# Two attention layers on one core: later stores, a joined border, halved splits, and extra identity transposes on TensorE

## The edit

The block that clears layer 0's semaphores is gone; GpSimd clears them in the queries stage of layer 1 instead. The last two groups of key norms are stored in the queries stage, behind its loads of the context, out of a tile `rT` that now outlives the seam. The split of x in the queries stage (both layers) is made in two halves, and TensorE waits for the second only at its 17th product. A helper lets TensorE transpose the identity `n` times into a PSUM tile that nobody reads any more; it is called at the end of both attention drains and inside them, at the start, at the end and behind the last chunk of the seam, and at the start of the queries stage of layer 1.

```diff
     def end_layer(self):
-        with self.nc.Block() as block:
-            @block.gpsimd
-            def _(pool):
-                for s in self.sems:
-                    pool.sem_clear(s)
-        self.layer.close()
+        spent = self.layer, self.sems
         self.layer, self.sems = ExitStack(), []
+        return spent
...
+def keep_turning(pe, out, ident, n):
+    for _ in range(n):
+        pe.transpose(out, ident[:], ident[:])
...
 def queries_phase(...)          # gpsimd, sync, tensor, scalar, vector
                         ahead.load_r(pool, r_in, 0, tile)
+                for s in spent:
+                    pool.sem_clear(s)
...
                 ahead.load_N(sp, ctxN_in[0])
+                if rms:
+                    for n in (GROUPS_K - 2, GROUPS_K - 1):
+                        store_r(sp, r_in.rearrange("(h b) k -> h (b k)", h=H), rT, n, r_stored)
...
                     sp.wait_ge(sc_moved, 16 * TILES_B)
+                    sp.wait_ge(r_stored, 16 * (CH - GK * (GROUPS_K - 2)))
...
+                if rms:
+                    keep_turning(pe, ps[:, 3, 0:128], ident, 9)
                 pe.wait_ge(xlo_s, 1)
                 for n in range(H):
                     query(n)
+                pe.wait_ge(xlo_s, 2)
...
-                act.activation(x_hi[:], xnT[:].rearrange("p c b q -> p c (b q)"), ACT.Copy).then_inc(xhi_s, 1)
+                for half in range(2):
+                    xs = slice(HALF * Q * half, HALF * Q * (half + 1))
+                    act.activation(x_hi[:, :, xs], xnT[:].rearrange("p c b q -> p c (b q)")[:, :, xs], ACT.Copy)\
+                       .then_inc(xhi_s, 1)
...
-                dve.wait_ge(xhi_s, 1)
-                dve.tensor_tensor(x_lo[:], xnT[:].rearrange("p c b q -> p c (b q)"), x_hi[:],
-                                  ALU.subtract).then_inc(xlo_s, 1)
+                for half in range(2):
+                    xs = slice(HALF * Q * half, HALF * Q * (half + 1))
+                    dve.wait_ge(xhi_s, half + 1)
+                    dve.tensor_tensor(x_lo[:, :, xs], xnT[:].rearrange("p c b q -> p c (b q)")[:, :, xs], x_hi[:, :, xs],
+                                      ALU.subtract).then_inc(xlo_s, 1)
...
 def attention_phase(...)        # tensor, drain
                     for u in range(TILES_B, TILES_B + 7):
                         route(TILES_B * (NB - 1) + u)
+                        if u == TILES_B + 1:
+                            pe.wait_ge(scores_taken, SLOTS_B * NB)
+                            keep_turning(pe, S_ps[0][:, 0:128], ident, 9)
                         rest(NB - 1, u)
+                    keep_turning(pe, S_ps[0][:, 0:128], ident, 6)
...
 def seam_phase(..., rT)         # sync, tensor
-                for n in range(BLOCKS_K - 4, GROUPS_K):
+                for n in range(BLOCKS_K - 4, GROUPS_K - 2):
                     store(n)
...
+                keep_turning(pe, r_ps[:, 0:128], ident, 10)
                 for i in range(CH + 9):
                     if i < CH:
                         chunk(i)
+                    if i == CH:
+                        pe.wait_ge(sq_s, M * CH)
+                        keep_turning(pe, ps[:, 0, 0:128], ident, 18)
...
                         if i == chain_at(n) + 8:
                             turn_r(n)
+                keep_turning(pe, ps[:, 0, 0:128], ident, 6)
```

More of the change, by code:

```diff
@@ L356, in queries_phase @@
 def queries_phase(k, tag, rms, xnT, A_hi, A_lo, ahead, qd, ctxT_in, ctxN_in, mask_in, r_in, Wq, ident, sc_d,
-                  sc_rows):
+                  sc_rows, spent, rT):
     nc = k.nc
@@ L367, in queries_phase @@
             sem(n) for n in ("wl", "wh", "mm_n", "sq", "red", "root", "chain"))
-        sc_turned, sc_taken, sc_stored, sc_moved, sc_zero = (
-            sem(n) for n in ("sc_turned", "sc_taken", "sc_stored", "sc_moved", "sc_zero"))
+        sc_turned, sc_taken, sc_stored, sc_moved, sc_zero, r_stored = (
+            sem(n) for n in ("sc_turned", "sc_taken", "sc_stored", "sc_moved", "sc_zero", "r_stored"))
     kept = ahead.kept
@@ L1387, in wait, with store_r, seam_phase @@
         sp.wait_ge(self.cleared, 16 * self.pieces)
-def seam_phase(k, X, xnT, ident, ready, A_hi, A_lo, Bw, weights, Wq, Wq_in, ctxT_in, r_out):
+def store_r(sp, r_out, rT, n, stored):
+    for i in range(GK * n, min(GK * (n + 1), CH)):
+        j, w = i - GK * n, keys_of(i)
+        sp.dma_start(r_out[:, 128 * i:128 * i + w], rT[H * j:H * (j + 1), n % 2, 0:w]).then_inc(stored, 16)
+def seam_phase(k, X, xnT, ident, ready, A_hi, A_lo, Bw, weights, Wq, Wq_in, ctxT_in, r_out, rT):
     nc = k.nc
@@ L1412, in seam_phase @@
         root, r, t = (k.sb(f"s_{n}", [128, 2, GK * H]) for n in ("root", "r", "t"))
-        rT = k.sb("s_rT", [128, 2, 128])
         fa, xn, u = k.sb("s_fa", [128, DC, D]), k.sb("s_xn", [128, NB, D]), k.sb("s_u", [128, 2, D])
@@ L1450, in store @@
                     sp.wait_ge(g_rows, n + 1)
[L1451 to L1455, removed]
+                    store_r(sp, r_out, rT, n, stored[n % 2])
                 for n in range(1, 4):
@@ L1471, in _ @@
                 for i in range(2):
-                    sp.wait_ge(stored[i], 16 * sum(group_cols(n) // H for n in range(i, GROUPS_K, 2)))
+                    sp.wait_ge(stored[i], 16 * sum(group_cols(n) // H for n in range(i, GROUPS_K - 2, 2)))
             @block.gpsimd
@@ L2130, in experts_phase, with attention_layer @@
     k.phase = k.whole
-def attention_layer(k, layer, X, xnT, ident, identR, part, a, scratch, following=None, ready=None, experts=None):
+def attention_layer(k, layer, X, xnT, ident, identR, part, a, scratch, following=None, ready=None, experts=None,
+                    first=None):
     nc = k.nc
@@ L2149, in attention_layer @@
             Wq = hold(made, "Wq", [128, DC * H * HD]) if rms else None
+            rT = hold(made, "rT", [128, 2, 128]) if rms else None
             with ExitStack() as early:
@@ L2156, in attention_layer @@
                     seam_phase(k, X, xnT, ident, ready, A_hi, A_lo, Bw, weights, Wq, a["Wq1"], a["ctxT"],
-                               r_rows.rearrange("(h b) k -> h (b k)", h=H))
+                               r_rows.rearrange("(h b) k -> h (b k)", h=H), rT)
                     spent.append(k.end_stage())
@@ L2172, in attention_layer @@
             queries_phase(k, f"{t}q", rms, xnT, A_hi, A_lo, ahead, qd, a["ctxT"], a["ctxN"], a["mask"], r_rows, Wq,
-                          ident, sc_d, sc_rows)
+                          ident, sc_d, sc_rows, first[1] if first else (), rT)
             spent.append(k.end_stage())
+            if first:
+                first[0].close()
         routing = load_shared = None
@@ L2213, in program @@
         attention_layer(k, 0, X, xnT, ident, identR, part, a, scratch, following=between)
-        k.end_layer()
-        attention_layer(k, 1, X, xnT, ident, identR, part, a, scratch, ready=between,
+        first = k.end_layer()
+        attention_layer(k, 1, X, xnT, ident, identR, part, a, scratch, ready=between, first=first,
                         experts=(token_rows, result_rows, out))
```

## The program it belongs to

```python
x = x + L0_xattn(layernorm(x), ctx, mask)      # x (8, 100, 256), ctx (8, 1444, 128), 16 heads of 128
x = x + L0_ffn(layernorm(x))                   # ternary weights
x = x + L1_xattn(layernorm(x), ctx)            # q = rmsnorm(x Wq, gq), k = rmsnorm(ctx Wk, gk)
x = x + L1_moe(layernorm(x))                   # 64 experts, top 6, 2 shared

attn = softmax(q @ k.T / sqrt(128)); out = (attn @ v) @ Wo
rmsnorm(t, g) = t * rsqrt(mean(t * t) + 1e-5) * g
```

## The kernel as it stood

| what | value |
|---|---|
| time, median of 3 executions | 2124.58 us |
| time of the profiled execution | 2114.19 us |
| its span | 2112.4 us |
| PE busy | 1984.2 us (94%) |
| DVE busy | 1524.8 us (72%) |
| ACT busy | 1310.8 us (62%) |
| POOL busy | 472.8 us (22%) |
| mean granted TensorE clock | 0.978 |

### Profiler output for the unedited kernel

One profiled execution on the slowest core, in us unless ns is written; L12 is line 12 of the kernel. 1 busy time (PEld: TensorE's weight loads), 2 busy tenths in 40 slices (PEclk: granted clock), 3 DMA queues, 4 the chain that ended last, 5 costly groups with the idle time before them and its releaser, 6 DMA issues. The chain is left out here.

```text
span 2112.4 us, 36268 instructions
## 1 busy us (share of the span) xinstructions
PE 1984.2 (94%) x10882; PEld 1696.3 (80%) x10882; DVE 1524.8 (72%) x4585; ACT 1310.8 (62%) x3164; POOL 472.8 (22%) x767
## 2 busy tenths in 40 slices
PE   6899999999999899999699999999999998999992
PEld 5799899889889677888577888898888886677762
DVE  4587887887787498877548788888788784555555
ACT  3676777777777487888347787777777773222220
POOL 0000000000000277776002113223223122233331
PEclk9999999999999899999899999999999999999996
DMA  5454144144230210010417555465455441899995
GB/s 175 164 206 183 45 189 183 54 180 183 65 151 1 109 63 23 24 56 4 135 49 195 146 153 155 142 162 154 132 153 167 111 120 35 259 312 314 316 292 176
DMA packets 131636, 302.89 MB, mean 143 GB/s; under 512 B 19467, under 2 KB 77195, under 8 KB 122635
## 3 DMA queue, kind: packets, MB, share of 16 engines
q1 hardware_dynamic: 105626, 208.67, 29.9%
q0 software_dynamic: 25840, 92.15, 15.6%
HBM read 208.77 MB, written 91.97 MB: 142 GB/s over the span
## 5 line engine op out<-in xcount | busy, mean ns | idle before, releaser
L877 DVE TENSOR_TENSOR l_e_lo<-l_T,l_e_hi 128x512 fp32r<-128x512 f32 (+3 forms) x624 | 369.6, 620 | 226.7 <-ACT l_e_hi L1013 226.4
L1013 ACT ACTIVATE l_e_hi<-l_T 128x512 fp32r<-128x512 f32 (+1 forms) x624 | 317.6, 582 | 296.0 <-PE l_T L710 295.9
L710 PE MATMUL l_T<-ident,l_E 128*128 128x128 f32 (+1 forms) x2496 | 300.5, 269 | 6.7 <-DVE l_e_lo L877 5.9
L1005 ACT ACTIVATE l_E<-l_E,l_negm 128x512 f32<-128x512 f32 (+1 forms) x416 | 298.2, 729 | 9.8 <-DVE l_negm L861 9.6
L710 PEld LDWEIGHTS l_T<-ident,l_E 128*128 128x128 f32 (+1 forms) x2496 | 274.4, 140 | 23.8 <-issue 13.2
L690 PE MATMUL l_S<-l_ctxT_hi,l_q_hi 128*128 128x512 f32 (+3 forms) x624 | 262.9, 421 | 6.2 <-DVE l_mx L855 3.5
L737 PE MATMUL l_O<-l_e_hi,l_ctxN_hi 128*128 128x384 f32 (+1 forms) x704 | 253.9, 361 | 2.7 <-DVE xnT L904 2.7
L739 PE MATMUL l_O<-l_e_hi,l_ctxN_lo 128*128 128x384 f32 (+1 forms) x704 | 244.7, 348 | 0.0
L738 PE MATMUL l_O<-l_e_lo,l_ctxN_hi 128*128 128x384 f32 (+1 forms) x704 | 244.3, 347 | 0.0
L1605 ACT ACTIVATE s_sq<-s_ps 128x512 f32<-128x512 f32 (+1 forms) x364 | 215.5, 598 | 40.9 <-PE s_ps L1518 15.6
L692 PE MATMUL l_S<-l_ctxT_hi,l_q_lo 128*128 128x512 f32 (+3 forms) x624 | 237.5, 381 | 0.0
(11 more groups left out here) (298 smaller groups left out, 4098.4 us busy)
## 6 DMA issues: line engine op xcount, KB each, us to landing
token_rows<-zero SPq DMA_DIRECT2D x56, 1024.0 KB
ex_wgu<-in_wgu SPq DMA_DIRECT2D x101, 352.0 KB
ex_wd<-in_wd SPq DMA_DIRECT2D x101, 192.0 KB
l_side<-r_rows POOLq DMA_DIRECT2D x32, 564.1 KB, 4.3
ex_rows<-token_rows SPq DMA_DIRECT2D x101, 128.5 KB, 6.0
l_ctxT_raw<-in_ctxT SPq DMA_DIRECT2D x16, 722.0 KB, 6.9
l_ctxN_raw<-in_ctxN SPq DMA_DIRECT2D x16, 704.0 KB
l_q_raw<-q_rows SPq DMA_DIRECT2D x42, 192.0 KB, 4.9
```

The costliest lines, as they stand in the source:

```text
L710: ins = pe.transpose(T_ps[c][0:w, 128 * j:128 * j + rows], E[0:rows, buffer_of(b, t), lo:lo + w], ident[0:rows, 0:rows])
L877: dve.tensor_tensor(e_lo[:, TB * c:TB * c + n, at:at + rows], T_ps[c][:, 0:128 * n].rearrange("p (j q) -> p j q", j=n)[:, :, 0:rows], e_hi ...
L1005: act.activation(E[0:rows, buffer_of(b, t), lo:lo + w], said, ACT.Exp, bias=negm[0:rows, t:t + 1], accum_out=den[0:rows, kk, c:c + 1]).the ...
L1013: act.activation(e_hi[:, TB * c:TB * (c + 1), at:at + rows], T_ps[c][:, :].rearrange("p (j q) -> p j q", j=TB)[:, :, 0:rows], ACT.Copy).th ...
```

## On the chip

Run time went down by 0.78%.

The changed kernel takes 2100.89 us, the median of 4 executions (2096.17 to 2107.47), against 2123.47 us for four of the kernel before (2113.62 to 2127.18). The ratio on record is 0.9922, with a 95% interval of 0.9894 to 0.9951: 10 to 23 us less, about 16.6 at its middle. The two medians stand 22.6 us apart, so the size of the gain is known only roughly. Thirteen later executions of the kernel before had a median of 2116.76 us. The traced execution of the changed kernel is its slowest (2107.47 us, span 2105.5) and that of before near the fastest of its kernel (2114.19 us, span 2112.4), so the spans differ by only 6.9 us and the time is better followed stage by stage. In the column after, the gaps ahead of the first products of the seam and of layer 1 are partly filled with transposes.

The account below looks back on a forecast made before the run. TensorE was taken to bound the stages inside; at the borders everything waits, then TensorE runs at its lower level. Terms 4.2 + 5.5 + 1.7 + 1 + 8 - 1.5 = 18.9 us gave 2105 us, between 2095 and 2114.

Parts of the forecast that it names:

- The block that cleared layer 0's semaphores: Border between layer 0 and the seam: the semaphore clears hold about 4.5 us on the path; 4.2 us taken as gain.
- The stores of the last norms: End of the seam: ScalarE waits 6.73 us for SyncE's last stores; moving them gains 5.5 us.
- the halved splits ahead of layer 1's queries: Start of layer 1's queries: the first query needs only half of 1.54 + 1.82 us, giving back 1.7 us.
- the wrong queue: Layer 1's queries: moved stores stand ahead of query stores in SyncE's queue, so 5.5 us taken where 6.3 us are left.
- The clock: Two drains, seam start, queries stage: 15.5 us lost to TensorE's lower level; transposes win back half, 8 us.
- the 2 us put down to the start of the seam by analogy: Start of the seam: about 2 us lost to TensorE's lower clock level, an estimate within the 15.5 us.
- their own cost: Transposes landing on the path, mostly the closing six of a stage: cost about 1.5 us.
- The halved split of layer 0: Queries stage of layer 0: the halved split gives back perhaps 1 us.
- the border terms: Border ahead of layer 1's queries: 5.5 us for the moved stores and 1.7 us for the halved splits.
- the clock term: Drains, seam start and queries stage: 8 us won back by transposes, with 1.5 us as their cost.

## Looking back

### Why the prediction was right in the time and wrong in two of its terms

The main cause of the gain is that two borders became short, not that TensorE kept its clock: the border between the layers by 4.5 us, the one between the seam and layer 1's queries by 7.6 us (6.4 against a second trace), of which 4.1 (2.3) were left some 30 us later. In between, TensorE waited 7.6 us for a store of queries that is slow beside the loads of the key norms. With all the identity transposes taken out of the changed kernel it took 0.9927 of the time before (0.9904 to 0.9950), nearly the 0.9922 of the whole change; with the transposes alone it took 1.0000 (0.9982 to 1.0017). The traces agree: from the first scores of layer 0 to those of layer 1 it took 1035.1 and 1032.4 us before, 1021.9 in the changed kernel and 1024.5 without the transposes, which are thus worth 2.6 us there.

- **The block that cleared layer 0's semaphores (forecast 4.2 us): right.** TensorE's gap between the layers fell from 6.98 to 2.51 us, and it is 2.50 us with the transposes taken out, so all 4.5 us are the block.
- **The stores of the last norms and the halved splits ahead of layer 1's queries (forecast 5.5 and 1.7 us): right at the border, and about half or more of it given back.** TensorE's gap between the last key norms and the first query product fell from 10.5 us (9.3 in a second trace of the kernel before) to 2.9 us. But the first 16 query products then take 27.8 instead of 24.3 (23.7) us. Net, the first product behind those 16 comes 4.1 (2.3) us earlier behind the last norm, not 7.2. With the last eleven stores put back into the seam it comes 3.3 us later; the halved split gave 1.5 us at the border, and two kernels that differ in it show nothing of that at this product (34.1 us with it, 32.6 without).
- **What was held to take some of it back was the wrong queue.** The forecast feared that the moved stores stand ahead of the query stores in SyncE's queue, and took off 0.8 us for it. With the moved stores issued behind the first two query stores, the first query store still took 14.4 us to land and TensorE still waited 6.93 us for it ahead of the 13th query product (7.58 us in the changed kernel). With GpSimd's 2.2 MB of key-norm loads held back instead, the store landed in 3.7 us instead of 14.0, that wait was gone, and the 17th product came 9.0 us earlier. So it is beside these loads, which begin at the border, that the store is slow. Counted from the stage's first load, the store has landed after 19.9 us in the kernel before, 20.5 with the eleven stores back in the seam, 21.7 with them behind the query stores and 22.2 in the changed kernel, whether it was issued after 11.5, 8.9, 7.3 or 8.2 us; without the transposes it was issued only after 17.8 us and still had landed after 22.7. With the loads held back it has landed after 11.8. So an earlier start of TensorE mostly made it wait for the store longer: 7.58 us, where the two traces of the kernel before show 1.1 and 2.4. Its clock is the smaller part of that, since without the transposes it waited 6.29 us. Which resource the store and the loads share so that it lands in 14.0 us beside them and in 3.7 without them, no run here shows.
- **The clock (forecast 8 us, half of the 15.5 counted as lost): the step that failed.** It took the transposes to fill the idle time ahead of the slow stretches, and so to win back half of all that was lost at PEclk 0.50 in the two drains, the seam and the queries stage. The idle time is there in the trace of the kernel before: gaps of 6.98 and 10.49 us ahead of the two starts, and in the drains PE is busy for 1.9 of the 3 us from 698 and for 1.2 of the 3 us from 1749. The count of the loss is about right too: the 2 us put down to the start of the seam by analogy are 4.4 us at 0.50 there (724.25 to 728.65 us), that is 2.2, and without the transposes the same count gives 6 x 0.28 = 1.7 us, where the seam takes 1.6 us longer. It takes a product at 0.50 for twice as long, and the starts of the context products are 1.84 times as far apart (0.374 against 0.203 us). What failed is how much of it the transposes win back. The changed kernel without transposes differs from the one with them by 1.6 us in the seam and by 0.6 us from the last key norm to the 17th product of the queries stage. In the queries stage the clock can hardly pay, since the store bounds it, and in the wait of 7.6 us PEclk falls to 0.50 besides and stays there up to 1027 us, where without that wait it is 1.00 throughout. In the drain of layer 1 the same 12 of 34 context products of the last group are slow with the transposes (from 1745.3 us) as without (from 1757.9 us in the kernel before): a gap of 1.45 us behind VectorE's work, 2 us ahead of them, is left open. The drain of layer 0 is 2.7 us shorter, but that was also so in the changed kernel without transposes. So about 2.6 us stand to the transposes' account where 8 less 1.5 for their own cost were forecast, and 5.3 with the drain of layer 0, whatever made that fast. The 1.5 is the author's estimate, and no run isolates it: in the changed kernel the closing six take 0.82 us at the end of the drain of layer 0 and as much at the end of the seam.
- **The halved split of layer 0 (forecast 1 us): 1.8 to 2.1 us in these traces**, from the start to the first score product; but that stretch runs from 72.7 to 75.6 us in five kernels with the halved split and from 76.6 to 78.7 us in three traces without it, so the sign is sure and the size is rough. No run changed this split alone.
- **Why the total still fits.** Of the forecast 18.9 us, the trace shows 15.0 (12.6 against the second trace of before) up to the first scores of layer 1. Behind it only the transposes in the last drain could add, and that drain stayed slow; attention of layer 1 runs from 659.9 to 664.7 us and the experts from 303.9 to 311.1 us over eight traces. The measured ratio is worth 10 to 23 us and holds both numbers. That the forecast's 2105 us came out near the 2100.89 is in part luck: the border terms were too large by 3.1 to 4.9 us and the clock term, with its cost, by 1.2 to 3.9; the start gave about 1 of it back, and the medians stand 22.6 us apart where the traces show 12.6 to 15.0.

Left open: why the drain of layer 0 is slow in both traces of the kernel before (26.4 and 26.5 us), and fast (23.7 us) with the transposes alone, without them when the borders and splits are changed, and in the four traces with both. No run here separates a small shift in time from an effect of the transposes.

### What to carry to other kernels

Before time is put down to a stage border, look at what the stage then waits for. Here the first query product came 7.6 us earlier behind the last norm, but the first query store had landed 22.2 us behind the stage's first load instead of 19.9, and only 4.1 us of the 7.6 were left behind it. A long landing (14 us where the same 800 KB take 3.7) pointed here to loads of another queue, and the first thing to try is to delay the loads that nobody needs yet. Filler work for TensorE paid here, 1.6 us, at the start of the seam, where TensorE bounds the work. Where a store bounded it, or a gap of 5.35 us lay ahead of the filler or one of 1.27 us behind it, it paid 0.6 us or nothing that could be told from the spread.

### What the runs showed of the hardware

Right behind transposes of the identity in fp32 TensorE was at full speed sooner. In the kernel before with the transposes alone, ten of them took 2.37 us at PEclk 0.50 right ahead of the seam; the second product behind them took 0.45 us, the third 0.39, and PEclk was 0.98 from 724 to 725 us. In the kernel before the first 4.4 us of products ran at 0.50 (0.76 us the first, 0.63 each behind it). All five traces with these transposes have a seam of 277.6 to 278.0 us, the three without them one of 279.2 to 279.7. Ahead of the queries, behind a gap of 5.35 us, nine of them were not enough: the first 3.5 us of products behind them still ran at 0.50 (0.54 us each). The trace lists these transposes as MATMUL.

The batches of layer 1's attention come in steps. One takes 80.6 or 82.2 us, another 81.0 or 82.5 us, in traces of programs that do not differ there. One such place, at a wait of 0.90 us for VectorE, in the kernel before and then in the changed one:

```profile
1264.00:1276.00 12.00, 11.10 (x70) 9.34 (x69) 8.00 (x32) 6.66 (x21) 2.57 (x5) 1.00 0.57 162
```

```profile
1249.00:1261.00 12.00, 11.10 (x57) 9.20 (x56) 7.52 (x31) 5.55 (x18) 2.57 (x5) 0.86 0.59 164
```

The busy time is the same, the clock is 1.00 in one and 0.86 in the other: 12 x 0.14 = 1.7 us. One such batch stands in each of the two traces of the kernel before, two to four in the others. Up to three more or fewer are the up to 5 us by which attention of layer 1 differs between the traces, and they hide any gain of that size in the total. Why the clock fell at one such wait and not at another, no run here shows.
